# One filter piece's load moved ahead of the LoRA loads, and five rows of statistics moved from VectorE to ScalarE, in a normalised 3x3 convolution on eight cores

## The chip, the cores and the metric

The kernel runs on the eight NeuronCores of one Trainium2 chip, the same program on each. Each core takes one of the eight images and the whole filter. Cores 0 to 3 are one die, 4 to 7 the other. The metric is the device time in microseconds of the slowest core.

## The reference

Input x is 8 x 256 x 80 x 80 in fp32. Per image:

```
g   = group_norm(x, 32 groups, eps 1e-5)          # 8 channels a group, over all 80x80 pixels
out = x + conv3x3(g, W0) + 2 * B . conv3x3(g, A)  # W0: 256x256x3x3, A: rank 8, B: 256x8
```

Since everything is linear, the kernel adds 2 B.A into W0 and does one convolution. The mean and the variance of the 8 channels of a group are needed before any normalised pixel can be multiplied.

## The kernel before

**Data.** The 256 input channels are two halves of 128 partitions, called c = 0 and c = 1. `xs` holds x of one core in fp32; it is loaded in quarters of 20 rows (1600 columns, 800 KB), the last quarter as two loads of 10 rows (400 KB each). `w_full` holds the filter, [128, c, 9 taps, 256]; each half c is loaded in two pieces, taps 0 to 5 (768 KB) and taps 6 to 8 (384 KB), as `W_PARTS` says. The LoRA factors lie in 16 partitions of `common` and come by three small loads (80, 64 and 8 KB) that touch 8 rows each.

**Loads.** All loads are issued by the sync engine (SP) in program order on one queue: the three of LoRA (these wait for a memset of GpSimd, semaphore `zeros_ready`), then the four filter pieces (L307), then the ten pieces of x (L315).

**Start of the filter path.** TensorE makes ten products B.A (L960, called n = 0 to 9, five for each half of the input channels; n = 6 and later wait for the norm below), VectorE merges each into `w_full` (L556). ScalarE takes the sum of squares of each filter piece as it lands (L414, order c0 taps 0 to 5, c0 taps 6 to 8, c1 taps 0 to 5, c1 taps 6 to 8). When all four are there, TensorE adds them over the partitions (L954, "norm product"), VectorE makes a scale for the filter out of it (L688 to L704), and ScalarE and VectorE round the filter to an fp16 high part `w_hi` (L436) and a low part `w_lo` (L710). The norm product stands in TensorE's order between n = 5 and n = 6.

**Statistics.** For each half c, VectorE takes the statistics of the quarters 1 and 3 in pieces of 5 rows, 400 columns (L585, `take_pieces`), ScalarE those of the quarters 0 and 2 in two passes each (L397 the mean, L402 the squares about it, `take_stats`). `bn_aggr` puts the records together (L620 for c = 0, L644 for c = 1), then come sums over the group, the variance (L635, L655), the root on ScalarE (L420), and the scale `row_scale` (L675).

**Convolution.** The 3x3 convolution is a Winograd one along the rows: six points, in six units of two points. VectorE makes the transformed rows `t_rows` (L738, L754), ScalarE rounds them to the fp16 high part of `u` (L460, L450), VectorE makes the low part (L774), and TensorE multiplies (L986). The first unit runs half by half of the input channels: for c = 0, two tile groups of 24 products with `w_hi` and 12 with `w_lo`, 72 in all; then the same for c = 1. The order on each engine is written out by hand.

**The end.** VectorE adds the last unit's products into `xs` (L935), SP stores.

Of the kernel before, what the change touches and what calls it, by code (L numbers as in the profile page):

```python
# [21 lines left out]
BF16 = mybir.dt.bfloat16  # L22
# [4 lines left out]
CH, H, W = 256, 80, 80  # L27
NC = CH // P
# [9 lines left out]
W_PARTS = ((0, 6), (6, 9))  # L38
# [44 lines left out]
QUARTER_ROWS = H // QUARTERS  # L83
QUARTER = QUARTER_ROWS * W
PIECE = 400
PIECES = QUARTER // PIECE

ACT_QUARTERS = (0, 2)
ACT_COLS = ((QUARTER, QUARTER), (QUARTER, QUARTER))
DVE_PIECES = [[(q, piece) for q in range(QUARTERS) for piece in range(PIECES)  # L90
               if q not in ACT_QUARTERS or piece * PIECE >= ACT_COLS[c][ACT_QUARTERS.index(q)]] for c in range(NC)]
CONSTS = 6 + GROUPS_IN_BLOCK + NC * len(ACT_QUARTERS)
RECORDS = [len(ACT_QUARTERS) + 2 * len(DVE_PIECES[c]) for c in range(NC)]

# [18 lines left out]
def build(nc, x, w0t, lora_t, out):  # L113
# [3 lines left out]
    with ExitStack() as ctx:  # L117
        def sb(name, shape, dt):
            return ctx.enter_context(nc.sbuf_tensor(name, shape, dt))

        def sem(name):
            return ctx.enter_context(nc.semaphore(name))


        xs = sb("xs", [P, 2, NC, SLOT_ROWS, W], F32)
# [7 lines left out]
        prod = sb("prod", [P, NC, NJ, PLANE], F32)  # L133
# [42 lines left out]
        lora_junk = t_rows[0:RANK].rearrange("p c t k w -> p (c t k w)").bitcast(BF16)  # L176
        w_junk = w_lo[:].rearrange("p c j t n -> p (c j t n)").bitcast(BF16)
        x_junk = ([u[:, 1, c, hl].rearrange("p t k w -> p (t k w)").bitcast(BF16) for c in range(NC) for hl in range(2)]
                  + [prod[:, c, j, :].bitcast(BF16) for c in range(NC) for j in (4, 5)])

        lora_loaded = sem("lora_loaded")
        w_loaded = [[sem(f"w_loaded{c}{part}") for part in range(2)] for c in range(NC)]
        x_loaded = [[sem(f"x_loaded{c}{q}") for q in range(QUARTERS + 1)] for c in range(NC)]
# [45 lines left out]
        def quarter(c, q):  # L229

            r0 = 1 + q % 2 * QUARTER_ROWS
            return xs[:, q // 2, c, r0:r0 + QUARTER_ROWS, :].rearrange("p h w -> p (h w)")
# [69 lines left out]

        @block.sync
        def _(sp):
            def load_w(c):
                for part, (t0, t1) in enumerate(W_PARTS):
                    sp.dma_start(w_full[:, c, t0:t1, :], w0t[c * P:(c + 1) * P, t0:t1, :]  # L307
                                 ).then_inc(w_loaded[c][part], 16)

            def load_x(c):  # L310


                for n, (half, slot_row, r0, r1) in enumerate(((0, 1, 0, 20), (0, 21, 20, 40), (1, 1, 40, 60),
                                                              (1, 21, 60, 70), (1, 31, 70, 80))):
                    sp.dma_start(xs[:, half, c, slot_row:slot_row + r1 - r0, :].rearrange("p h w -> p (h w)"),  # L315
                                 x_v[c, :, r0 * W:r1 * W]).then_inc(x_loaded[c][n], 16)

            sp.wait_ge(zeros_ready, 1)
            sp.dma_start(lora[0:RANK, 0:LORA_B + CH], lora_t.rearrange("r t n -> r (t n)")).then_inc(lora_loaded, 16)
            sp.dma_start(lora[RANK:2 * RANK, 0:LORA_PART * CH],  # L320
                         lora_t[:, 1:1 + LORA_PART, :].rearrange("r t n -> r (t n)")).then_inc(lora_loaded, 16)
            sp.dma_start(lora[RANK:2 * RANK, LORA_B + CH:LORA_B + 2 * CH], lora_t[:, TAPS * TAPS, :]
                         ).then_inc(lora_loaded, 16)
            for c in range(NC):
                load_w(c)
            for c in range(NC):
                load_x(c)

            def store(half, c):
                sp.dma_start(out_v[c, :, half * HALF_ROWS * W:(half + 1) * HALF_ROWS * W],  # L330
                             xs[:, half, c, 1:HALF_ROWS + 1, :].rearrange("p h w -> p (h w)")
                             ).then_inc(stored, 16)


            for c in range(NC):
                sp.wait_ge(y_done, Y_ENDS_1 + TILE_ROWS * (c + 1))
                store(0, c)

            sp.wait_ge(y_done, Y_B0 + 2 * TILE_ROWS)
            store(1, 0)  # L340

            last_out = out_v[1, :, HALF_ROWS * W:H * W].rearrange("p (t n) -> p t n", t=HALF_TILES)
            last_rows = xs[:, 1, 1, 1:HALF_ROWS + 1, :].rearrange("p (t r) w -> p t (r w)", r=TILE_ROWS)
            for g, (t0, t1, _) in enumerate(LAST_GROUPS):
                sp.wait_ge(y_done, Y_B0 + TILE_ROWS * (PRODS + 1 + g))
                sp.dma_start(last_out[:, t0:t1, :], last_rows[:, t0:t1, :]).then_inc(stored, 16)

            sp.wait_ge(stored, 16 * (NC + 1 + len(LAST_GROUPS)))

        @block.gpsimd  # L350
        def _(pool):
# [9 lines left out]
            for c in range(NC):  # L361
                for n, cols in enumerate(ACT_COLS[c]):
                    nc.gpsimd.memset(stats[:, c, n, 0:1], float(cols)).then_inc(consts_ready, 1)
# [26 lines left out]
        def _(act):  # L390
            def take_stats(c, n, between=lambda: None):

                q, cols, record = ACT_QUARTERS[n], ACT_COLS[c][n], stats[:, c, n, :]
                at = len(ACT_QUARTERS) * c + n
                act.wait_ge(x_loaded[c][q], 16)
                rows = quarter(c, q)[:, 0:cols]
                nc.scalar.activation(x_junk[2 * at][:, 0:cols], rows, ACT.Identity, scale=1.0 / cols,  # L397
                                     accum_out=record[:, 1:2]).then_inc(rec_mean, 1)
                between()

                act.wait_ge(rec_mean, at + 1)
                nc.scalar.activation(x_junk[2 * at + 1][:, 0:cols], rows, ACT.Square, scale=-1.0,  # L402
                                     bias=record[:, 1:2], accum_out=record[:, 2:3]).then_inc(rec_ready, 1)
# [82 lines left out]
            def first_w_hi():  # L486
                act.wait_ge(w_scale_ready, 1)
                round_w(0)

            take_stats(0, 0, first_w_hi)  # L490
            round_w(1)
            take_stats(0, 1)
            round_w(2)
            take_stats(1, 0, lambda: take_root(0))

            act.wait_ge(scale_ready, 1)
# [589 lines left out]
```

## Time and profile before

| | |
|---|---|
| time, median of 3 runs | 189.46 us (189.02 to 189.85) |
| profiled execution, its own time | 188.69 us |
| its span, slowest core (core 3) | 186.9 us |
| spans of the 8 cores | 186.5, 186.9, 186.8, 186.9, 185.3, 186.7, 186.5, 186.6 us |
| TensorE busy | 169.5 us, 91% of the span |
| VectorE busy | 166.5 us, 89% |
| ScalarE busy | 83.0 us, 44% |
| chain that ended last | TensorE 72%, VectorE 15%, DMA 5% |

The span is from the first to the last instruction of a core; the profiled execution's time is 1.8 us over its longest span. In the views below a row gives first the start and then the duration, in us; "[idle ... <- X]" is the time the engine stood still before it, and what ended that.

### The profile page before, as it was taken

The page shows a single profiled execution, that of the slowest core. Times are in us where ns is not written, and L with a number is a line of the kernel's source. Part 1 is how long each engine was busy: PE and PEld are TensorE (multiplying, and loading weights), DVE is VectorE, ACT ScalarE, POOL GpSimd, SP SyncE. Part 2 cuts the span into 40 slices and gives each one's busy share as a digit, 9 for nine tenths or more (in the row PEclk, how much of TensorE's full clock was granted, in tenths as well). Part 3 has the DMA queues.
Part 4 walks back from the last instruction along what each step waited for, and adds up shares of the span by engine and source line. Part 5 has one row for each costly group of instructions (what it writes and reads, how often), then busy time and mean ns, then how long its engine had stood idle before and what let it go on. Part 6 is the DMA issues. An engine that isn't in the chain of part 4 may idle for free.

```text
span 186.9 us, 2353 instructions; the slowest of 8 cores (185.3 to 186.9 us)
## 1 busy us (share of the span) xinstructions
PE 169.5 (91%) x936; PEld 96.4 (52%) x936; DVE 166.5 (89%) x204; ACT 83.0 (44%) x90; POOL 3.5 (2%) x43
## 2 busy tenths in 40 slices
PE   7855917999999999999999999999999999999980
PEld 4312314455555555555555555555555555555570
DVE  3063998899999999999999999999999999999982
ACT  3838887797769564634374080014550111000000
POOL 5000001000000000000000000000000000000000
PEclk9955555699999999999999999999999999999999
DMA  3999998000000000000000000000000000664727
GB/s 74 274 293 330 325 350 290 10 0 0 2 0 0 4 0 0 0 4 0 0 0 4 0 0 2 0 4 0 0 0 0 4 0 0 260 263 182 307 107 288
DMA packets 2938, 15.76 MB, mean 84 GB/s; under 512 B 344, under 2 KB 352, under 8 KB 2528
## 3 DMA queue, kind: packets, MB, share of 16 engines
q1 hardware_dynamic: 2928, 15.62, 24.0%
q8 instruction: 7, 0.11, 0.2%
q14 instruction: 3, 0.02, 0.0%
HBM read 9.07 MB, written 6.55 MB: 84 GB/s over the span
## 4 chain that ended last, share of the span: by engine, by line
PE 72%; DVE 15%; DMA 5%; issue 2%; ACT 2%; SPq 1%; POOL 0%; DVEq 0%; POOLq 0%
PE ps L986 70%; DMA w_full<-w0t_dram 5%; DVE stats L585 4%; DVE xs L935 2%; DVE common L738 1%; DVE t_rows L754 1%; ACT w_lo L414 1%; DVE w_full L556 1%; PE ps L960 1%; DVE w_lo L710 1%; DVE xs L682 1%; ACT u L460 1%; DVE u L774 1%; SPq L307 0%; PE ps L970 0%
## 5 line engine op out<-in xcount | busy, mean ns | idle before, releaser
L986 PE MATMUL ps<-u,w_hi 128*128 128x395 f16 (+3 forms) x588 | 104.7, 333 | 1.5 <-ACT u L460 1.5
L986 PEld LDWEIGHTS ps<-u,w_hi 128*128 128x128 f16 x588 | 57.5, 99 | 44.2 <-issue 3.4
L986 PE MATMUL ps<-u,w_lo 128*128 128x395 f16 (+3 forms) x294 | 53.9, 329 | 0.0
L986 PEld LDWEIGHTS ps<-u,w_lo 128*128 128x128 f16 x294 | 28.6, 98 | 20.2
L472 ACT ACTIVATE prod<-ps,bias,evac_scale 128x800 f32<-128x800 f32 x16 | 15.5, 1013 | 28.1 <-PE ps L986 15.1
L450 ACT ACTIVATE u<-t_rows,row_scale 128x1600 f16<-128x1600 f32 (+1 forms) x12 | 18.2, 1516 | 13.2 <-DVE t_rows L764 9.6
L774 DVE SCALAR_TENSOR_TENSOR u<-t_rows,row_scale,u 128x1600 f16<-128x1600 f32 (+1 forms) x14 | 22.7, 1642 | 1.2 <-ACT u L460 0.7
L738 DVE SCALAR_TENSOR_TENSOR common<-xs 128x1600 f32<-128x1600 f32 (+2 forms) x16 | 22.5, 1403 | 0.0
L556 DVE SCALAR_TENSOR_TENSOR w_full<-ps,w_full 128x512 f32<-128x512 f32 (+1 forms) x10 | 6.0, 632 | 9.9 <-ACT w_lo L414 8.9
L960 PE MATMUL ps<-common 16*128 16x512 f32 (+1 forms) x20 | 12.9, 811 | 0.7 <-DMA common<-lora_dram 0.7
L804 DVE SCALAR_TENSOR_TENSOR xs<-prod,xs 128x800 f32<-128x800 f32 x12 | 11.2, 984 | 0.0
L470 ACT ACTIVATE prod<-ps,evac_scale 128x800 f32<-128x800 f32 x4 | 3.7, 928 | 16.3 <-PE ps L986 16.3
L836 DVE TENSOR_TENSOR xs<-prod,xs 128x1600 f32<-128x1600 f32 x6 | 10.8, 1822 | 0.1
L427 ACT ACTIVATE xs<-xs,neg_mean 128x1600 f32<-128x1600 f32 (+2 forms) x7 | 10.7, 1539 | 0.1
L935 DVE SCALAR_TENSOR_TENSOR xs<-ps,evac_scale,xs 128x400 f32<-128x400 f32 (+2 forms) x20 | 9.3, 542 | 0.6 <-PE ps L986 0.6
L960 PEld LDWEIGHTS ps<-common 16*128 16x128 f32 (+1 forms) x20 | 5.1, 262 | 6.8 <-issue 5.4
L761 DVE SCALAR_TENSOR_TENSOR t_rows<-common 128x800 f32<-128x800 f32 x8 | 7.9, 993 | 0.3
L585 DVE BATCH_NORM_STATS2 stats<-xs 128x6 f32<-128x400 f32 x16 | 8.1, 562 | 0.0
L436 ACT ACTIVATE w_hi<-w_full,w_scale 128x768 f16<-128x768 f32 x8 | 7.2, 924 | 1.8 <-DVE w_full L576 1.7
L754 DVE SCALAR_TENSOR_TENSOR t_rows<-xs,common 128x400 f32<-128x400 f32 (+2 forms) x8 | 7.9, 987 | 0.1
L925 DVE SCALAR_TENSOR_TENSOR xs<-ps,evac_scale,xs 128x800 f32<-128x800 f32 x8 | 7.8, 1045 | 0.1
L764 DVE SCALAR_TENSOR_TENSOR t_rows<-common 128x800 f32<-128x800 f32 x8 | 7.9, 985 | 0.0
(93 smaller groups left out, 99.7 us busy)
## 6 DMA issues: line engine op xcount, KB each, us to landing
xs<-x_dram SPq DMA_DIRECT2D x6, 800.0 KB, 17.8
out_dram<-xs SPq DMA_DIRECT2D x3, 1600.0 KB, 5.7
xs<-x_dram SPq DMA_DIRECT2D x4, 400.0 KB, 19.7
w_full<-w0t_dram SPq DMA_DIRECT2D x2, 768.0 KB, 7.8
out_dram<-xs SPq DMA_DIRECT2D x1, 800.0 KB, 3.6
w_full<-w0t_dram SPq DMA_DIRECT2D x2, 384.0 KB, 8.8
out_dram<-xs SPq DMA_DIRECT2D x1, 480.0 KB, 3.6
out_dram<-xs SPq DMA_DIRECT2D x1, 320.0 KB, 3.1
```

The lines of the kernel that those rows point to most:

```text
L427: nc.scalar.activation(rows, rows, ACT.Identity, bias=neg_mean[:, c:c + 1]).then_inc(act_centred, 1)
L450: nc.scalar.activation(flat(u[:, s % 2, c, 0, tiles_of(g)]), flat(t_rows[:, c, tiles_of(g)]), ACT.Identity, scale=row_scale[:, c:c + 1]).t ...
L472: nc.scalar.activation(dst, src, ACT.Identity, scale=evac_scale[:, j:j + 1], bias=bias[:, SHARE_OF[j], co:co + 1]).then_inc(prod_ready, 1)
L585: nc.vector.bn_stats(stats[:, c, at:at + 2, :].rearrange("p n k -> p (n k)"), quarter(c, q)[:, piece * PIECE:(piece + 1) * PIECE]).then_in ...
L738: nc.vector.scalar_tensor_tensor(out=both_points(common[:, c, tiles], k), in0=two_rows(half, c, near, tiles, k), scalar=scalar, in1=two_ro ...
L754: nc.vector.scalar_tensor_tensor(out=both_points(t_rows[:, c, tiles], k), in0=two_rows(half, c, 0, tiles, k), scalar=A2 * B2, in1=both_poi ...
L774: nc.vector.scalar_tensor_tensor(out=flat(u[:, s % 2, c, 1, tiles_of(g)]), in0=flat(t_rows[:, c, tiles_of(g)]), scalar=row_scale[:, c:c + ...
L804: nc.vector.scalar_tensor_tensor(out=y, in0=plane(part[:, co, :]), scalar=scalar, in1=y, op0=ALU.mult, op1=ALU.add).then_inc(y_done, 1)
L836: nc.vector.tensor_tensor(y, part.rearrange("p c (t w) -> p c t w", w=W), y, ALU.add).then_inc(y_done, 1)
L935: nc.vector.scalar_tensor_tensor(out=y, in0=src, scalar=evac_scale[:, at + row:at + row + 1], in1=y, op0=ALU.mult, op1=ALU.add).then_inc(y ...
L960: nc.tensor.matmul(ps[:, n % 8, 0:cols], lora[0:rows, at:at + P], lora_bb[0:rows, 0:cols], start=True, stop=True).then_inc(delta_ready, 1)
L986: return nc.tensor.matmul(plane(ps[:, bank_of(k, co) + bank, 0:(t1 - t0) * W])[:, :, o0:o1], w[:, ci, UNITS[s][1][k], kw, co * P:(co + 1) ...
```

## The change

Two things are edited. First, SP issues the load of taps 6 to 8 of half c = 0 before everything else, without waiting for `zeros_ready`; the other three filter pieces keep their order behind the LoRA loads. Second, for half c = 1 alone, ScalarE's second statistics record covers 25 rows (2000 columns) instead of 20, and now waits for the first part of quarter 3 as well; VectorE takes seven pieces of that half instead of eight. The scratch that ScalarE's passes write their unused output to is made larger.

```diff
-ACT_COLS = ((QUARTER, QUARTER), (QUARTER, QUARTER))
+
+ACT_COLS = ((QUARTER, QUARTER), (QUARTER, QUARTER + PIECE))
 DVE_PIECES = [[(q, piece) for q in range(QUARTERS) for piece in range(PIECES)
-               if q not in ACT_QUARTERS or piece * PIECE >= ACT_COLS[c][ACT_QUARTERS.index(q)]] for c in range(NC)]
+               if q not in ACT_QUARTERS and QUARTER + piece * PIECE >= ACT_COLS[c][q // 2]]
+              for c in range(NC)]
...
-                  + [prod[:, c, j, :].bitcast(BF16) for c in range(NC) for j in (4, 5)])
+                  + [prod[:, c, 4:6, :].rearrange("p j n -> p (j n)").bitcast(BF16) for c in range(NC) for _ in range(2)])
...
-            def load_w(c):
-                for part, (t0, t1) in enumerate(W_PARTS):
+            def load_w(c, parts):
+                for part in parts:
+                    t0, t1 = W_PARTS[part]
...
+            load_w(0, (1,))
             sp.wait_ge(zeros_ready, 1)
...
-            for c in range(NC):
-                load_w(c)
+            load_w(0, (0,))
+            load_w(1, (0, 1))
             for c in range(NC):
                 load_x(c)
...
                 act.wait_ge(x_loaded[c][q], 16)
-                rows = quarter(c, q)[:, 0:cols]
+                if cols > QUARTER:
+                    act.wait_ge(x_loaded[c][q + 1], 16)
+                r0 = 1 + q % 2 * QUARTER_ROWS
+                rows = xs[:, q // 2, c, r0:r0 + cols // W, :].rearrange("p h w -> p (h w)")
```

On SP's queue, from the first instruction of the program, the loads stood so before (`common` is where the LoRA factors go; a row with x2 or x3 stands for so many alike):

```order
L319 DMA common<-lora_dram 8x2560
L320 DMA common<-lora_dram 8x2048
L322 DMA common<-lora_dram 8x256
L307 DMA w_full<-w0t_dram 128x1536
L307 DMA w_full<-w0t_dram 128x768
L307 DMA w_full<-w0t_dram 128x1536
L307 DMA w_full<-w0t_dram 128x768
L315 DMA xs<-x_dram 128x1600 x3
```

and now they stand so:

```order
L310 DMA w_full<-w0t_dram 128x768
L323 DMA common<-lora_dram 8x2560
L324 DMA common<-lora_dram 8x2048
L326 DMA common<-lora_dram 8x256
L310 DMA w_full<-w0t_dram 128x1536 x2
L310 DMA w_full<-w0t_dram 128x768
L318 DMA xs<-x_dram 128x1600 x3
```

One load of 128x768 elements went from the fifth place to the first. The first large filter piece of half c = 1 is the sixth load in both, with the same loads ahead of it in another order.

On VectorE, the work between the first unit's c = 0 rows and the aggregation of the statistics of c = 1, before (`u` is the fp16 input of the products, BN_STATS is a statistics piece):

```order
L585 BN_STATS stats<-xs 128x6 x2
L738 SCALAR_TENSOR_TENSOR common<-xs 128x800
L754 SCALAR_TENSOR_TENSOR t_rows<-xs,common 128x800
L585 BN_STATS stats<-xs 128x6 x6
L774 SCALAR_TENSOR_TENSOR u<-t_rows,row_scale,u 128x800
L644 BN_AGGR turn_in<-stats 128x2
```

and now:

```order
L592 BN_STATS stats<-xs 128x6 x2
L745 SCALAR_TENSOR_TENSOR common<-xs 128x800
L761 SCALAR_TENSOR_TENSOR t_rows<-xs,common 128x800
L592 BN_STATS stats<-xs 128x6 x5
L781 SCALAR_TENSOR_TENSOR u<-t_rows,row_scale,u 128x800
L651 BN_AGGR turn_in<-stats 128x2
```

One piece of six is gone ahead of the aggregation. On ScalarE the same stretch keeps its order, and its two passes of statistics are longer:

```order
L404 ACTIVATE prod,stats<-xs 128x2000
L457 ACTIVATE u<-t_rows,row_scale 128x800
L409 ACTIVATE prod,stats<-xs,stats 128x2000
L443 ACTIVATE w_hi<-w_full,w_scale 128x768
L508 ACTIVATE evac_scale<-evac_table,w_power 128x14
L434 ACTIVATE xs<-xs,neg_mean 128x1680
L434 ACTIVATE xs<-xs,neg_mean 128x800
L427 ACTIVATE std<-var 128x1
```

The two passes read 2000 columns where they read 1600; what stands behind them, down to the root of the variance, is as it was.

## Rows read from the trace of the kernel before

**Rows 1.** The chain that ended last, core 3: start, us, engine and line

```profile
3.51 10.19 DMA w_full<-w0t_dram
13.70 0.02 issue
13.72 2.41 ACT w_lo L414 x4
...
16.83 2.01 PE ps L960 x2
...
26.34 0.40 DVE turn_in L620
...
46.15 0.64 ACT u L460
46.79 0.05 issue
46.84 2.29 PE ps L986 x12
49.13 0.02 issue
49.15 129.30 PE ps L986 x762
```

**Rows 2.** SP's waits, then single rows of the timeline, core 3

```profile
SPq L319 <- POOL common L352: 0.6, 1, 0.6
1.28 0.39 SPq L319 DMA_DIRECT2D common<-lora_dram  x1
2.59 2.09 SPq L307 DMA_DIRECT2D w_full<-w0t_dram  x4
5.40 6.58 PE L960 MATMUL ps<-common 16*128 16x512 f32 x12 [0.69 <-DMA common<-lora_dram]
...
16.62 1.54 ACT L397 ACTIVATE u<-xs 128x1600 bf16<-128x1600 f32 x1 [0.50 <-DMA xs<-x_dram]
...
27.26 1.54 ACT L397 ACTIVATE prod<-xs 128x1600 bf16<-128x1600 f32 x1 [0.69 <-DMA xs<-x_dram]
```

**Rows 3.** Stretches of core 3: busy times of five engines, TensorE clock, DMA share, GB/s

```profile
0.50:1.50 1.00, 0.38 (x2) 0.28 (x3) 0.22 (x1) 0.77 (x1) 0.76 (x6) 1.00 0.00 0
2.00:3.00 1.00, 1.00 (x6) 0.69 (x5) 0.88 (x3) 0.22 (x2) 0.95 (x20) 1.00 0.56 131
3.00:4.00 1.00, 1.00 (x7) 0.71 (x5) 0.52 (x3) 0.00 (x0) 0.00 (x0) 1.00 0.57 86
5.00:13.00 8.00, 6.58 (x12) 2.59 (x12) 2.82 (x5) 5.11 (x8) 0.00 (x0) 0.73 0.99 277
```

**Rows 4.** The timeline of core 4, the first and last steps of the same path

```profile
12.34 1.48 ACT L414 ACTIVATE w_lo<-w_full 128x1536 bf16<-128x1536 f32 x1 [1.98 <-DMA w_full<-w0t_dram]
31.07 6.47 PE L986 MATMUL ps<-u,w_hi 128*128 128x400 f16 x24 [1.15 <-ACT u L460]
```

**Rows 5.** The timeline of core 7: LoRA products and norm product

```profile
5.46 9.75 PE L960 MATMUL ps<-common 16*128 16x512 f32 x12 [0.74 <-DMA common<-lora_dram]
16.19 0.56 PE L954 MATMUL ps<-squares,ones 128*128 128x6 f32 x2 [0.98 <-ACT w_lo L414]
```

**Rows 6.** The timeline of core 3: statistics of c = 1 up to its first products

```profile
34.70 1.52 ACT L397 ACTIVATE prod<-xs 128x1600 bf16<-128x1600 f32 x1
37.16 2.95 DVE L585 BATCH_NORM_STATS2 stats<-xs 128x6 f32<-128x400 f32 x6
37.27 0.96 ACT L450 ACTIVATE u<-t_rows,row_scale 128x800 f16<-128x800 f32 x1 [0.96 <-DVE t_rows L754]
38.14 1.61 ACT L402 ACTIVATE prod<-xs,stats 128x1600 bf16<-128x1600 f32 x1
40.98 0.39 DVE L644 BATCH_NORM_AGGREGATE turn_in<-stats 128x2 f32<-128x54 f32 x1
44.08 0.20 ACT L420 ACTIVATE std<-var 128x1 f32<-128x1 f32 x1 [0.60 <-DVE var L655]
44.55 0.16 DVE L664 RECIPROCAL root<-std 128x1 f32<-128x1 f32 x1
48.04 1.05 DVE L774 SCALAR_TENSOR_TENSOR u<-t_rows,row_scale,u 128x800 f16<-128x800 f32 x1
```

**Rows 7.** TensorE in the first unit, core 3: the products, then granted clock by stretch

```profile
32.42 5.95 PE L986 MATMUL ps<-u,w_hi 128*128 128x400 f16 x24 [1.15 <-ACT u L460]
38.21 2.20 PE L986 MATMUL ps<-u,w_lo 128*128 128x400 f16 x12
46.84 4.52 PE L986 MATMUL ps<-u,w_hi 128*128 128x400 f16 x24 [0.33 <-ACT u L460]
...
35.00:36.00 1.00, 1.00 (x4) 0.52 0.00 0
36.00:37.00 1.00, 1.00 (x7) 1.00 0.07 16
```

**Rows 8.** TensorE on core 4, one stretch: busy time, granted clock, DMA share, GB/s

```profile
35.00:36.00 1.00, 1.00 (x5) 0.67 0.08 16
```

## The prediction

> **What bounds the kernel now.** I read the chain that ended last first, since it says which stage still decides the end. From 49.15 us on it is nothing but TensorE: 762 products of the convolution in 129.30 us, 0.17 us each, without a wait [rows 1]. Nothing that the change touches lies behind that point, so the whole question is how much earlier this run of products can start. Ahead of 49.15 the chain goes backward through four stages. VectorE's work on c = 1 (aggregation, root, transform) ends in ScalarE's rounding at 46.15. Before it lies the same for c = 0 (aggregation at 26.34). Before that, the filter: ScalarE squares the last two filter pieces from 13.72 on, the norm product follows, and at 16.83 comes the product n = 6. And all of it hangs on a load: the piece c = 1, taps 0 to 5, for which ScalarE waits until 13.70 [rows 1].
>
> Then the start of the timeline, for what happens before 13.70. SP waits 0.6 us for GpSimd's memset before it issues the first LoRA load at 1.28, so it could issue from 0.68 on; the filter pieces are issued from 2.59 [rows 2]. The stretches show the DMA engines idle until 2, and half idle from 2 to 4 (share 0.56 and 0.57, 131 and 86 GB/s), then full from 5 to 13 (0.99, 277 GB/s) [rows 3]. So the loads are at their limit from 5 us on, and there is room only at the very start. The quarters of x keep ScalarE waiting as well, 0.50 us at 16.62 and 0.69 us at 27.26 [rows 2]: they stand behind the filter on the same queue and come sooner only if the filter does.
>
> **Part 1, the early load.** It moves 128 x 768 fp32, 393 KB, from the busy time into the idle start. The three LoRA loads are still issued at about 1.28 (one issue costs SP about 0.4 us, 0.68 + 0.4 is before the memset's end), and three filter issues in place of four stand between them and x. What the load is worth has two bounds.
>
> Upper: all 393 KB are out of the way before the rest would have needed the engines. At 277 GB/s [rows 3] that is 1.42 us less to move ahead of the piece for which ScalarE waits at 13.70.
>
> Lower: the early load simply goes ahead of the LoRA loads and these keep the time and the gaps that they have now. Then the gain is the head start alone, 1.28 - 0.68 = 0.6 us [rows 2], and LoRA starts 1.42 - 0.6 = 0.8 us late.
>
> The half of the engines' time that is idle from 2 to 4 us (about 0.9 us) can be filled by the early load, since the LoRA loads are small and leave gaps; I take the middle, **1.0 us**, with LoRA about 0.5 us late (0 to 0.8).
>
> Is the way from there to the products one for one? Core 4 shows it: there ScalarE got the same filter piece at 12.34, that is 1.38 us before core 3, its first products of the unit started at 31.07, that is 1.35 us before core 3's 32.42 [rows 4, 7], and its span is 185.3 us against 186.9. The stages between, VectorE above all, are packed, so they pass an earlier start on.
>
> What a late LoRA costs: the twelve records of its first six products start at 5.40 and take 6.58 us, part of it at the lower clock, so they end at 12.0 [rows 2]. Started 0.5 us later, with all of the shift paid in time at half clock, they end by 13.0. The norm product, which stands behind them, needs ScalarE's squares, now ready at about 16.2, then at 15.2. Some 2 us of slack hide it on core 3. ScalarE's own squares of LoRA shift by the same 0.5, and it stands idle for 2.8 us before 13.72 now; that hides it too.
>
> The Trainium skill (DMA: Bandwidth & Descriptors, Queues, rings and completion order) says that on each DMA engine descriptors are consumed in ring order. By that rule the early load delays LoRA by its full length less the head start, which is the case of my lower bound; the sum below would come to 1.0 us by it, instead of 1.2. No row of before shows two loads in this order.
>
> **Part 2, the five rows.** VectorE loses one of six pieces ahead of the aggregation of c = 1: 2.95 / 6 = 0.49 us [rows 6]. ScalarE's passes grow by 400 columns. 800 columns take 0.96 us and 1600 take 1.61 [rows 6], so 400 more cost 0.33 us, twice. The first pass is followed by a wait of 0.96 us for VectorE [rows 6], which swallows its 0.33. The second ends 0.33 later: from 38.14 + 1.61 = 39.75 to 40.08 on core 3's present clock. VectorE's aggregation moves from 40.98 to 40.49 [rows 6], so the record is there 0.4 us ahead of it. Next on ScalarE are a rounding, three small things and the root: it was free 0.60 us before the root's start at 44.08 [rows 6], that is at 43.48, and now at 43.81; the variance is there at 43.59. So the root comes 0.27 earlier, not 0.49, and ends at 44.01. But VectorE did not stand waiting for the root: it was centring rows, and took the reciprocal at 44.55 [rows 6], now 44.06. The root is just in time, and VectorE keeps **0.43 to 0.49 us**. The added wait, for the first 10 rows of quarter 3, has the pass at 34.70 behind it [rows 6] and nothing before it that is short: this load is one issue behind the quarter that ScalarE already waits for.
>
> How much of this TensorE can use: on core 3 it stood idle for 0.33 us before c = 1 [rows 7]. The twelve products from 46.84 to 49.13 took 2.29 us [rows 1], at 0.17 each they are 2.04, so another 0.25 went in waiting, the last of it for the low part that VectorE makes at 48.04 to 49.09 [rows 6]. Together 0.58: room for the 0.45. On a core whose products of c = 0 run right up to those of c = 1, only the second 0.25 is there.
>
> **A loss on the way.** TensorE begins the first unit at 32.42 at half clock and is granted the full one at 35.97 (the stretch 35 to 36 has 0.52, the next 1.00) [rows 7]. If the products begin 1.0 us earlier and the clock rises when it did, the half-clock stretch is 4.55 us instead of 3.55 and costs 0.5 us more. Then c = 0 ends at 31.42 + 72 x 0.17 + 4.55 / 2 = 45.9, the twelve products of c = 1 reach the low part at 47.95 and not at 49.15: **1.2 us**. If the clock rises as long after the start as before, VectorE decides: 49.15 - 1.0 - 0.45, 1.45 us. In general TensorE's own side gives 0.68 + d / 2 for an early load worth d (32.42 + 12.24 + 3.55 / 2 + 2.04 = 48.47 at d = 0), VectorE's d + 0.45, and the smaller counts: 1.0 us at d = 0.6, and 1.4 at d = 1.42, or 1.87 there if the clock comes up in step. I take the fixed clock, since the slowest of eight cores sets the time.
>
> **The sum.** 1.0 + 0.45 - 0.25 = 1.2 us. The profiled execution has 188.69 us with a span of 186.9, so I expect a span of about 185.7 and a time of 187.5 for one like it. The median of the runs shown is 0.77 higher than the profiled time; against it the forecast is 189.46 - 1.2 = 188.26, said as 188.3. Changes within 0.5% of it, 0.95 us, can hardly be told from none with this kernel.
>
> **Rivals.**
> *LoRA late on one core.* On core 7 the LoRA products run slowly from the start: 9.75 us from 5.46, ending at 15.21, and the norm product starts at 16.19 [rows 5]. There is 0.98 us of slack, not 4. With LoRA 0.8 us late they end at 16.0 and the norm gains 0.2; with the statistics' 0.25 to 0.45 the core gains about 0.5 us. The slowest core sets the time: 188.9 us. One core of eight did this before; the longer idle time of TensorE before LoRA speaks for it. Chance 0.22. (By the ring order of the page of the Trainium skill named above, LoRA's delay is the 0.8 used here.)
> *The load was hidden anyway.* The DMA engines do not start sooner or the shared memory gives no more at the start, the piece lands at 13.7 as before, and only the statistics count: 0.3 to 0.45 us, 189.05. The idle engines up to 2 us speak against it. Chance 0.11.
> *The clock rises later.* The first unit's clock is granted at a time that I can't derive, and TensorE's pattern of work before it is shifted. Each us of delay costs 0.5. The gain is gone when it rises at about 38.4 instead of 35.97 (31.42 + 12.24 + 7.0 / 2 + 2.04 = 49.2), and at 40.4 the time is 1 us longer: 190.4. The products of core 4 began 1.35 us sooner than core 3's, and its clock came up no later (0.67 in the stretch from 35 to 36) [rows 8]. Chance 0.07.
> The forecast keeps 0.60, with a range of its own of 187.6 to 188.8.
>
> **How the numbers follow.** The range 187.6 to 189.3: below, the upper bounds (1.42 + 0.45 = 1.87); above, the two rivals in which only part of the gain comes, and the scatter of the runs. Left out are the clock's case and the tails, less than 2 in 10. Faster by over 0.5%, below 188.5: most of the forecast's own case, 0.54, and a little of the first rival, 0.02. Slower by over 0.5%: the clock, 0.07. The rest, 0.37, lies between.
>
> **What would show it.** ScalarE's wait for the filter piece ends near 12.7 on most cores, with LoRA's first product at 5.9 (5.4 to 6.2); the aggregation of c = 0 near 25.3; the first unit from 31.4; between the aggregation of c = 1 and that of c = 0 about 0.5 us less than now (14.64 from 26.34 to 40.98 [rows 1, 6]); ScalarE's root without an idle time before it; the run of 762 products from about 47.95. I am wrong if the piece still lands after 13.2, if VectorE waits for ScalarE before the aggregation of c = 1, if one core's norm product follows straight on slow LoRA products, or if TensorE is at half clock beyond 36.5 us.

## The result and the profile after

Beside runs of before the changed kernel has a median of 188.75 us against 189.51: ratio 0.9965, 95% interval 0.9953 to 0.9977. By the ratio it is 0.66 us faster, or 0.35%, which is less than the 0.5% that I had set as the bound, and about half of the forecast 1.2 us. A second group of runs of the same kernel gave 189.06 against 189.28, ratio 0.9992 (0.9973 to 1.0010), a gain of 0.15 us that can't be told from none. So how much the change is worth stays open: the two groups say 0.66 and 0.15 us. All medians and ratios here leave out disturbed runs, of which most groups had one to three between 213 and 218 us (with its one counted, the changed kernel's median is 188.80 us).

The profiled execution itself took 188.87 us with a longest span of 187.1 us (core 7), no better than the 188.69 and 186.9 of before. Engines and chain on its page:

```profile
PE 170.3 (91%) x936; PEld 96.6 (52%) x936; DVE 166.1 (89%) x203; ACT 83.4 (45%) x90; POOL 3.3 (2%) x43
...
PE 77%; DVE 14%; DMA 3%; issue 2%; ACT 1%; SPq 0%; POOL 0%; DVEq 0%; POOLq 0%
```

VectorE has one instruction and 0.4 us less, ScalarE 0.4 us more: the second edit. TensorE's share of the chain went from 72% to 77%. Where the extra comes from shows in the chain that ended last, core 7 (start, us, what), which answers to [rows 1]:

```profile
2.13 5.58 DMA common<-lora_dram
7.75 9.03 PE ps L967 x12
16.78 0.52 PE ps L961 x2
17.30 2.01 PE ps L967 x2
...
46.88 2.30 PE ps L993 x12
...
49.19 129.31 PE ps L993 x762
```

The chain no longer goes back to a filter piece. It goes back to the LoRA loads, and through six LoRA products (twelve records) that take 9 us. The last run of 762 products starts at 49.19, where it was 49.15 on core 3. The timeline of the same core:

```profile
7.75 9.03 PE L967 MATMUL ps<-common 16*128 16x512 f32 x12 [3.03 <-DMA common<-lora_dram]
...
12.64 1.49 ACT L421 ACTIVATE w_lo<-w_full 128x1536 bf16<-128x1536 f32 x1
14.13 0.83 ACT L421 ACTIVATE w_lo<-w_full 128x768 bf16<-128x768 f32 x1
...
16.71 0.59 PE L961 MATMUL ps<-squares,ones 128*128 128x6 f32 x2
...
35.24 1.85 ACT L404 ACTIVATE prod<-xs 128x2000 bf16<-128x2000 f32 x1
37.70 2.47 DVE L592 BATCH_NORM_STATS2 stats<-xs 128x6 f32<-128x400 f32 x5
38.68 1.95 ACT L409 ACTIVATE prod<-xs,stats 128x2000 bf16<-128x2000 f32 x1
41.04 0.36 DVE L651 BATCH_NORM_AGGREGATE turn_in<-stats 128x2 f32<-128x48 f32 x1
44.12 0.20 ACT L427 ACTIVATE std<-var 128x1 f32<-128x1 f32 x1
```

ScalarE starts on the piece on which everything hung at 12.64, without waiting for it (before: 13.65 on this core), and its squares are done at about 15.1. But the norm product starts only at 16.71, without a bracket: TensorE was never idle, it was still at the LoRA products. Before, it had waited for ScalarE on all eight cores; on this one it started at 16.19 [rows 5]. The lower half shows the second edit at work: five pieces, passes of 1.85 and 1.95 us in place of 1.52 and 1.61 [rows 6], and the root on ScalarE without an idle time ahead of it.

Why do the products take 9 us? One weight load each from before (core 3) and after (core 3), LoRA products:

```profile
5.94 0.18 PEld L960 LDWEIGHTS ps<-common 16*128 16x128 f32 x1 [0.24 <-issue]
```

```profile
8.47 0.33 PEld L967 LDWEIGHTS ps<-common 16*128 16x128 f32 x1 [0.52 <-issue]
```

The same load takes 0.18 us and 0.33 us: the full clock of 2.4 GHz, and the half of 1.2. The keep-busy products, sixteen that TensorE makes at the very start only to have work, end at 4.7 us. LoRA came at 5.2 to 5.7 us before, and 6.1 to 7.8 us after.

There is a second thing that the chain of core 7 does not show. Core 6 has nearly the same span (187.05 us against 187.09), and its chain is another one, with a last row of 846 products and not 762:

```profile
31.37 0.64 ACT u L467
32.01 0.25 issue
32.26 145.93 PE ps L993 x846
```

```profile
32.26 6.63 PE L993 MATMUL ps<-u,w_hi 128*128 128x400 f16 x24 [1.15 <-ACT u L467]
```

Its first 24 products take 6.63 us, where the same 24 take 4.23 at full clock: TensorE was at half clock until about 37.1 us. From 32.26 on it never waits for c = 1, so what the second edit gained there is hardly used on this core.

Last, the DMA engines on core 7 after, the stretches of [rows 3] (five engines' busy times, clock, DMA share, GB/s):

```profile
2.00:3.00 1.00, 1.00 (x6) 0.71 (x5) 0.88 (x3) 0.22 (x2) 0.95 (x20) 1.00 0.70 141
3.00:4.00 1.00, 1.00 (x7) 0.73 (x5) 0.52 (x3) 0.00 (x0) 0.00 (x0) 1.00 0.78 268
4.00:5.00 1.00, 0.72 (x4) 0.18 (x2) 0.00 (x0) 0.00 (x0) 0.00 (x0) 1.00 1.05 154
5.00:13.00 8.00, 5.25 (x7) 2.14 (x8) 1.09 (x2) 5.21 (x9) 0.00 (x0) 0.72 0.92 275
```

The stretch from 3 to 4 is filled as hoped (268 GB/s; core 3 before had 86). Averaged over the eight cores, by 5 us 0.63 MB are moved in place of 0.42: 0.21 MB more, of the 0.39 MB that went ahead. By 16 us it is 3.87 against 3.65 MB, so the lead stays; by 32 us it is 8.96 against 8.90, since the rate from 24 to 32 fell from 328 to 314 GB/s.

The following table is the mean over the eight cores, in us, worked out from the timelines of each profile (in brackets the latest core). "LoRA" is the start of its products, "took" how long the records ahead of the norm product run, "slow" on how many cores that is over 9 us, "piece" the start of ScalarE's squares of the c = 1 piece, "x" its first pass over x, "aggr." the aggregations for c = 0 and c = 1. In the rows "norm first" one product fewer stands ahead of the norm, in the row "rounding first" the pass over x stands behind the rounding of the filter on purpose.

| kernel | LoRA | took | slow | piece | norm | x | aggr. 0 | aggr. 1 less aggr. 0 |
|---|---|---|---|---|---|---|---|---|
| before | 5.39 | 7.28 | 1 | 13.36 | 15.90 (16.39) | 16.91 | 26.09 (26.46) | 14.65 |
| changed | 6.74 | 9.11 | 5 | 12.68 | 15.94 (17.13) | 16.44 | 26.17 (27.23) | 14.20 |
| changed, second profile | 6.75 | 9.31 | 6 | 12.47 | 16.07 (16.76) | 16.56 | 26.20 (26.86) | 14.17 |
| statistics alone | 5.45 | 7.36 | 1 | 13.29 | 15.83 (17.26) | 16.91 | 26.14 (27.33) | 14.17 |
| early load alone | 6.44 | 8.79 | 3 | 12.79 | 15.77 (16.46) | 16.66 | 26.09 (26.56) | 14.65 |
| changed, load on ScalarE's queue | 6.49 | 9.05 | 5 | 12.79 | 15.85 (16.19) | 16.85 | 26.10 (26.74) | 14.19 |
| changed, 30 keep-busy products | 7.08 | 6.47 | 0 | 12.56 | 15.13 (15.77) | 16.55 | 25.62 (26.12) | 14.16 |
| the same, second profile | 6.73 | 5.51 | 0 | 12.80 | 15.39 (16.20) | 16.86 | 25.95 (26.33) | 14.19 |
| statistics and 30 products, no early load | 6.67 | 6.30 | 0 | 13.81 | 16.36 (17.36) | 17.19 | 26.56 (27.44) | 14.17 |
| before with 8 keep-busy products | 5.45 | 9.75 | 8 | 13.99 | 16.53 (17.27) | 17.29 | 26.64 (27.35) | 14.67 |
| norm first | 6.46 | 6.94 | 0 | 12.63 | 15.29 (15.96) | 16.69 | 26.48 (27.20) | 14.21 |
| norm first, 30 products | 6.75 | 4.39 | 0 | 12.66 | 15.21 (15.91) | 16.63 | 26.47 (26.99) | 14.18 |
| changed, 30 products, rounding first | 7.11 | 6.83 | 0 | 12.63 | 15.24 (15.60) | 17.99 | 25.58 (26.01) | 14.17 |
| changed, one tap early | 6.28 | 8.99 | 5 | 12.41 | 15.77 (16.19) | 16.73 | 26.11 (26.71) | 14.18 |

Two cautions on this table. Each row is one execution. Where the loads stand as before (before, statistics alone, before with 8 keep-busy products, no early load) the piece comes at 13.29 to 13.99 and the aggregation of c = 0 at 26.09 to 26.64, so a difference of half a microsecond between two rows is not yet an effect; what holds on every core, such as who waits for whom, is the firmer evidence. And with 30 keep-busy products "LoRA" is not when the loads arrive: on five cores of the first profile, on four of the second and on all eight without the early load the LoRA products start straight behind the keep-busy ones, with no idle time between them.

### The profile page after: what moved, and what is told of

It reads as the page before. It is cut to its first block, busy times and chain, and to the rows that moved or that the text cites. A ratio compares the mean times of both kernels' runs of the same rounds, so it can differ in the third digit from the quotient of the medians.

```text
span 187.1 us, 2353 instructions; the slowest of 8 cores (185.3 to 187.1 us)
## 1 busy us (share of the span) xinstructions
PE 170.3 (91%) x936; PEld 96.6 (52%) x936; DVE 166.1 (89%) x203; ACT 83.4 (45%) x90; POOL 3.3 (2%) x43
## 4 chain that ended last, share of the span: by engine, by line
PE 77%; DVE 14%; DMA 3%; issue 2%; ACT 1%; SPq 0%; POOL 0%; DVEq 0%; POOLq 0%
PE ps L993 70%; PE ps L967 6%; DVE stats L592 3%; DMA common<-lora_dram 3%; DVE xs L942 2%; DVE common L745 1%; DVE t_rows L761 1%; DVE w_full L563 1%; DVE w_lo L717 1%; DVE xs L689 1%; ACT u L467 1%; DVE u L781 1%; PE ps L977 0%; PE ps L961 0%; POOL common L356 0%
## 5 line engine op out<-in xcount | busy, mean ns | idle before, releaser
L993 PE MATMUL ps<-u,w_hi 128*128 128x395 f16 (+3 forms) x588 | 103.1, 330 | 2.6 <-ACT u L467 2.6
L993 PEld LDWEIGHTS ps<-u,w_hi 128*128 128x128 f16 x588 | 56.8, 98 | 44.5 <-ACT u L467 2.4
L479 ACT ACTIVATE prod<-ps,bias,evac_scale 128x800 f32<-128x800 f32 x16 | 15.5, 1016 | 28.1 <-PE ps L993 15.1
L967 PE MATMUL ps<-common 16*128 16x512 f32 (+1 forms) x20 | 15.4, 947 | 3.0 <-DMA common<-lora_dram 3.0
L967 PEld LDWEIGHTS ps<-common 16*128 16x128 f32 (+1 forms) x20 | 5.9, 306 | 10.7 <-issue 7.0
L811 DVE SCALAR_TENSOR_TENSOR xs<-prod,xs 128x800 f32<-128x800 f32 x12 | 11.2, 986 | 0.0
L717 DVE SCALAR_TENSOR_TENSOR w_lo<-w_full,w_scale,w_hi 128x768 f16<-128x768 f32 x8 | 7.7, 1005 | 0.0
```

The source lines that it names most:

```text
L479: nc.scalar.activation(dst, src, ACT.Identity, scale=evac_scale[:, j:j + 1], bias=bias[:, SHARE_OF[j], co:co + 1]).then_inc(prod_ready, 1)
L717: nc.vector.scalar_tensor_tensor(out=w_part(w_lo, n), in0=g_tile(n), scalar=w_scale[:], in1=w_part(w_hi, n), op0=ALU.mult, op1=ALU.subtrac ...
L811: nc.vector.scalar_tensor_tensor(out=y, in0=plane(part[:, co, :]), scalar=scalar, in1=y, op0=ALU.mult, op1=ALU.add).then_inc(y_done, 1)
L967: nc.tensor.matmul(ps[:, n % 8, 0:cols], lora[0:rows, at:at + P], lora_bb[0:rows, 0:cols], start=True, stop=True).then_inc(delta_ready, 1)
L993: return nc.tensor.matmul(plane(ps[:, bank_of(k, co) + bank, 0:(t1 - t0) * W])[:, :, o0:o1], w[:, ci, UNITS[s][1][k], kw, co * P:(co + 1) ...
```

## The experiments

**Each edit alone.** The statistics without the early load put all four filter loads behind LoRA again:

```diff
-            load_w(0, (1,))
             sp.wait_ge(zeros_ready, 1)
...
-            load_w(0, (0,))
+            load_w(0, (0, 1))
             load_w(1, (0, 1))
```

> Only the second edit: the loads stand as before, the five rows of statistics are moved. Theory: the early load pays little because LoRA comes late, so the statistics alone give most of the 0.7 us: 0.25 to 0.45 us faster than before (ratio 0.9976 to 0.9987), LoRA's first product at 5.2 to 5.7 us, aggregation of c = 1 0.45 us nearer to that of c = 0. Rival (the load gave everything, the statistics nothing, since ScalarE's longer passes eat the gain): ratio 1.000.

Measured: 188.89 us, ratio 0.9989 (0.9973 to 1.0004). The distance between the aggregations fell from 14.65 to 14.17 us, 0.48, as worked out, but the interval reaches from a gain of 0.5 us to none. The opposite, the early load without the statistics:

```diff
-ACT_COLS = ((QUARTER, QUARTER), (QUARTER, QUARTER + PIECE))
+ACT_COLS = ((QUARTER, QUARTER), (QUARTER, QUARTER))
```

> Only the first edit: the early load, with the statistics as before. Theory: ScalarE gets the filter piece 0.5 to 1.2 us sooner on every core, but LoRA's products start at 6.1 to 7.8 us, run at half clock on most cores (9.75 us for the twelve records) and the norm product stands straight behind them on the slowest core, so the time is 0 to 0.4 us under before (ratio 0.998 to 1.000). Rival (the early load is worth its 1 us and the statistics cost something): ratio 0.995.

Measured: 189.35 us, ratio 1.0008 (0.9994 to 1.0022). The piece came 0.57 us sooner on the mean (12.79), LoRA 1.05 later (6.44), and the norm product only 0.13 sooner. The slow products were on three cores, not on most as I had expected; on those three, among them the two with the longest spans, the norm product stands straight behind them. The aggregation of c = 0 stands where it was, 26.09. The early load alone is worth nothing that can be measured; the rival that it is worth its 1 us is out.

**Is it the clock?** Thirty keep-busy products in place of sixteen:

```diff
-EARLY_BANK, EARLY_PRODUCTS = 7, 16
+EARLY_BANK, EARLY_PRODUCTS = 7, 30
```

> The changed kernel with 30 instead of 16 of the products that only keep TensorE busy at the very start, so that it does not stand idle from 4.7 us until LoRA comes. Theory (the late LoRA costs so much because its products find TensorE at half clock): the twelve records take 5.5 to 7 us instead of 9.75, the norm product waits for ScalarE's squares again, and the time is 0.5 to 1.0 us under the changed kernel, near 188.0. Rival (the lateness of the loads alone is the cost, the clock is not): no difference from the changed kernel, 188.8.

Measured: 188.50 us, ratio 0.9959 (0.9944 to 0.9974); again, in another group:

> The changed kernel with 30 keep-busy products once more, beside its own control. Theory: as in the first run of it, ratio 0.995 to 0.997 against before. Rival (the first run of it was luck, and it is no better than the changed kernel): 0.998 to 1.000.

188.47 us, ratio 0.9956 (0.9931 to 0.9981). The LoRA products start no sooner than in the changed kernel, but they take 6.5 and 5.5 us on the mean, on no core over 9, and the norm product comes at 15.13 and 15.39 instead of 15.94 and 16.07. The slowest core of the second of these profiles, core 2, whose first product follows at 6.13, shows the wait at the norm back:

```profile
6.13 5.07 PE L967 MATMUL ps<-common 16*128 16x512 f32 x12
...
15.14 0.56 PE L961 MATMUL ps<-squares,ones 128*128 128x6 f32 x2 [3.94 <-ACT w_lo L421]
...
17.38 1.54 ACT L404 ACTIVATE u<-xs 128x1600 bf16<-128x1600 f32 x1 [2.38 <-DMA xs<-x_dram]
18.91 0.92 ACT L443 ACTIVATE w_hi<-w_full,w_scale 128x768 f16<-128x768 f32 x1
19.86 1.02 DVE L717 SCALAR_TENSOR_TENSOR w_lo<-w_full,w_scale,w_hi 128x768 f16<-128x768 f32 x1 [1.36 <-ACT w_hi L443]
```

It shows what is late next, too: the first rounding of the filter stands behind ScalarE's wait for x, and VectorE waits 1.36 us for it. In time the step down from the changed kernel is 0.1 us by the ratios of the first pair (0.9965 and 0.9959) and 0.7 by those of the second (0.9992 and 0.9956). The pairs come from different groups of runs, and in both the intervals overlap, so the 0.5 to 1.0 us that I expected is not shown; the traces carry the mechanism, the times do not.

Two controls. Does it need the early load?

> No early load, the loads as before; the statistics moved; 30 keep-busy products. Theory (keeping TensorE busy is worth something only with the early load, since without it the norm product waits for ScalarE by 1 to 5 us anyway): like the statistics alone, ratio 0.998 to 0.9995, norm product at 15 to 16.5 us. Rival (the gain of the 30 products has nothing to do with the early load): as good as the run beside it with the early load, 0.996.

189.16 us, ratio 0.9983 (0.9966 to 1.0000): like the statistics alone, and its norm product, at 16.36, waits for ScalarE on all cores. The second run of 30 products with the early load stood in the same group of runs. Against it the piece comes 1.0 us later (13.81 and 12.80), the norm product as well (16.36 and 15.39), the aggregation of c = 0 0.6 us later, and by the ratios the time is 0.5 us longer, though the intervals overlap. So the early load does move the norm product by about what the sum gave it, once the LoRA products are out of the way. And does half clock alone do harm? Before, with 8 keep-busy products:

```diff
-EARLY_BANK, EARLY_PRODUCTS = 7, 16
+EARLY_BANK, EARLY_PRODUCTS = 7, 8
```

> The kernel before with 8 instead of 16 keep-busy products at the start: LoRA on time, its products at half clock. Theory (half clock alone is hidden by the slack of 1 us, it needs the late LoRA as well): the twelve records take 9.75 us on most cores, end at about 15.2, the norm product still waits for ScalarE's squares, and the time is within 0.2 us of before. Rival (half clock at this place costs by itself): 0.5 us or more slower.

189.36 us, ratio 1.0008 (0.9993 to 1.0022). On its core 7:

```profile
5.62 9.75 PE L960 MATMUL ps<-common 16*128 16x512 f32 x12 [2.61 <-DMA common<-lora_dram]
...
17.27 0.56 PE L954 MATMUL ps<-squares,ones 128*128 128x6 f32 x2 [1.90 <-ACT w_lo L414]
```

All eight cores take 9.75 us, and the norm product still waits for ScalarE, by 0.77 us or more. The piece itself came 0.6 us later in this profile than in that of before, with the same loads; with it at its old place some 0.1 to 0.2 us of wait would be left. So half clock is hidden while LoRA is on time, but only just; it takes the late LoRA and the half clock together.

**Why is LoRA late?** The early load on ScalarE's queue, so that SP's begins with LoRA:

```diff
-            load_w(0, (1,))
             sp.wait_ge(zeros_ready, 1)
...
         def _(act):
...
+            t0, t1 = W_PARTS[1]
+            act.dma_start(w_full[:, 0, t0:t1, :], w0t[0:P, t0:t1, :]).then_inc(w_loaded[0][1], 16)
             act.wait_ge(consts_ready, CONSTS)
```

> The changed kernel with the early load issued by ScalarE on its own queue, SP's queue beginning with LoRA. Theory A (LoRA is late because it stands behind the early load in the same rings): LoRA's first product is back at 5.2 to 5.9 us, its products at full clock, time 188.0. Theory B (the engines and the memory are shared, whichever queue it is): LoRA as late as in the changed kernel, 6.1 to 7.8 us, time 188.8.

189.03 us, ratio 0.9988 (0.9974 to 1.0003). LoRA starts at 6.49, 1.1 us late, with its own queue empty ahead of it. So theory A is out, and standing in the same queue is at most 0.25 us of the 1.35 (6.74 less 6.49). The DMA packets in the traces show where the rest goes. The packets of the first LoRA load (10 KB each) start at 2.33 us on the mean of all cores before, at 3.59 in the changed kernel and at 3.53 here, about when the early load's own packets run out (the last of them end at 3.6 to 4.5 us). LoRA waits for the early load's packets on the shared engines, whichever queue issued them. The Trainium skill (DMA: Bandwidth & Descriptors, Issuing engines are not separate DMA queues) says that loads of different engines run on the same 16 DMA engines and interleave. This run agrees that the engines are shared.

Then a third of the bytes, tap 8 alone (128 KB) in front, taps 6 and 7 as a load of their own in the old place:

```diff
-            load_w(0, (1,))
+            sp.dma_start(w_full[:, 0, 8:9, :], w0t[0:P, 8:9, :]).then_inc(w_loaded[0][1], 16)
             sp.wait_ge(zeros_ready, 1)
...
             load_w(0, (0,))
+            sp.dma_start(w_full[:, 0, 6:8, :], w0t[0:P, 6:8, :]).then_inc(w_loaded[0][1], 16)
...
-                act.wait_ge(w_loaded[c][part], 16)
+                act.wait_ge(w_loaded[c][part], 32 if c == 0 and part == 1 else 16)
```

> The changed kernel (16 keep-busy products) with only one of the three taps, 128 KB, loaded first; the two others of that piece follow at the place that the piece had before, as a load of their own. Theory (LoRA is late by the bytes ahead of it, less the head start): LoRA's first product at 5.4 to 6.0 us instead of 6.1 to 7.8, the norm product waits for ScalarE's squares on most cores, and the time is between before and the changed kernel or a little better, 188.7 to 189.2. Rival (any load ahead delays LoRA by 1 us or more, whatever its size): LoRA's first product after 6.3 us.

188.30 us, ratio 0.9937 (0.9913 to 0.9960), one of the two best. But not for my reason: LoRA starts at 6.28, 0.9 us late, five cores have slow products, and the aggregation of c = 0 is at 26.11 on the mean, as before. Going by bytes less the head start it should hardly have been late. By the packets its first load is not: it starts at 2.45 on the mean, 0.12 later than before. It is the second LoRA load (64 KB) that ends at 5.04 instead of 3.86; on five of the cores its packets take about 2 us each, where they took 0.6 to 0.8 on every core before. Why they do is open. In its profile little is better than in the changed kernel's: the norm product is 0.17 us sooner, and the latest aggregation comes at 26.71 against 27.23. The time rests on five runs, and what made them faster stays open.

**Other ways round the wait.** The norm product ahead of the sixth LoRA product instead of behind it:

```diff
-                if n == MERGES + 1:
+                if n == MERGES:
...
-            for n in range(MERGES + 1):
+            for n in range(MERGES):
                 merge(n)
             take_w_scale()
+            merge(5)
+            lo_w(0)
             merge(6)
-            lo_w(0)
-            merge(7)
             take_pieces(0, range(2))
+            merge(7)
+            take_pieces(0, range(2, PIECES))
             merge(8)
-            take_pieces(0, range(2, PIECES))
             merge(9)
```

> The changed kernel with the norm product ahead of the sixth LoRA product instead of behind it, and VectorE's sixth merge and first filter rounding moved behind and ahead to suit. Theory (the norm product stands behind slow LoRA products): one product less, 1.7 us at half clock, stands before it, so it waits for ScalarE's squares again on every core, though LoRA is as late and the clock as low as in the changed kernel; the time falls by 0.3 to 0.8 us against the changed kernel run beside it. Rival (the next limit, the first quarter of x, stands at the same place): under 0.2 us.

189.17 us, ratio 0.9994 (0.9982 to 1.0006), beside 0.9992 (0.9973 to 1.0010) for the changed kernel in this group:

> The changed kernel once more, unaltered, for comparison with the other runs of this group: ratio 0.995 to 0.998, LoRA's first product after 6 us and the norm product straight behind slow products on some cores. Rival (it was only by luck of one chip that it was faster than before at all): 1.000.

The unaltered kernel missed its 0.995 to 0.998, and the rival's 1.000 lies inside its interval. Its profile repeats the mechanism: LoRA's first product at 6.75, slow products on six cores, the norm product straight behind them on seven. With the norm first, the norm product waits for ScalarE again and comes at 15.29, 0.78 sooner than in the kernel beside it, but the aggregation of c = 0 comes at 26.48, 0.28 later. From the norm to the aggregation it is 11.2 us in place of 10.1: one product and one merge more now lie behind the norm, with one rounding ahead of them. My edit moved the cost, it did not remove it. The time came out as the rival said, under 0.2 us, but not for its reason (the first quarter of x). With 30 keep-busy products as well:

> The same with 30 products at the start as well, so both remedies together. Theory: the two remove the same wait, so they don't add: within 0.3 us of the better of the two alone, about 188.2 to 188.5. Rival (each has a wait of its own): 0.5 us better than either.

188.91 us, ratio 0.9981 (0.9968 to 0.9994), norm at 15.21, aggregation at 26.47: not the sum of the two. Its aggregation is later than with the 30 products alone (25.62 and 25.95), and so is its time by the ratios (0.9959 and 0.9956), though the intervals overlap; it missed the 188.2 to 188.5 that I expected.

What did follow from the trace of the 30 products is to take the rounding out from behind the wait for x. This kernel keeps the 30 products:

```diff
-            take_stats(0, 0, first_w_hi)
+            first_w_hi()
+            take_stats(0, 0)
             round_w(1)
```

> The changed kernel with 30 keep-busy products and, on ScalarE, the first rounding of the filter ahead of the first pass over the first quarter of x instead of behind it. Theory (with LoRA's wait gone, what holds VectorE is the rounding that stands behind ScalarE's wait for x, at 16 to 17.5 us, which the early load hardly moves): the rounding starts at about 17 instead of 18.1 us, VectorE's wait for it goes, and the time falls 0.2 to 0.5 us below the run with 30 products alone. Rival (the later passes of statistics then hold the aggregation): no gain or a loss.

188.08 us, ratio 0.9932 (0.9908 to 0.9956), five runs: 1.3 us under before by the ratio, and 0.4 by the medians under the 30 products beside it, whose interval (0.9931 to 0.9981) overlaps. On its core 6, the slowest:

```profile
17.41 0.94 ACT L443 ACTIVATE w_hi<-w_full,w_scale 128x768 f16<-128x768 f32 x1 [2.03 <-DVE w_scale L712]
18.25 1.52 ACT L404 ACTIVATE u<-xs 128x1600 bf16<-128x1600 f32 x1
18.80 1.01 DVE L718 SCALAR_TENSOR_TENSOR w_lo<-w_full,w_scale,w_hi 128x768 f16<-128x768 f32 x1
```

The rounding starts as soon as the scale is there, and VectorE's wait is gone. From norm to aggregation it is 10.34 us on the mean, against 10.56 in the profile of the 30 products beside it, so the step has a trace behind it, of 0.2 us, and no clear time. With the one-tap kernel it is the fastest of all; the two can't be told apart.

## Why the prediction was half right

**What was right.** The measured 188.8 lies in the range, the sign is right, and the last run of products still takes 129.3 us. Part 2 came out as worked out, up to the aggregation and the root: one piece of 0.49 us less, 0.33 us more for each of ScalarE's passes, the first swallowed by the wait behind it, no wait for the record, the root just in time. The two aggregations moved 0.45 us closer together (14.65 to 14.20). The filter piece came at 12.68 on the mean, 12.13 to 13.61 where I had said near 12.7 on most cores.

**The step that failed** is in part 1: "LoRA about 0.5 us late (0 to 0.8)", and with it "Some 2 us of slack hide it". LoRA came 1.35 us late on the mean, up to 2.3 (core 7, 5.46 to 7.75). My upper bound took the lateness for a matter of ring order, the early load's length less its head start, 0.8 us. Putting the load on another queue left 1.1 us of it, and a third of the bytes 0.9. And I charged the shift "in time at half clock" only to the part after the clock falls. In fact TensorE then had a longer idle time between the keep-busy products and LoRA, 1.4 us and more in place of 0.5 to 1.0. Four of eight cores had the half clock through all twelve records (9.75 us) and core 7 through all but the first two; over all cores they end at 15.8 on the mean instead of 12.7. Of the wait of 4.3 us that the norm product had on core 3 nothing was left, and it stood behind them on seven cores of eight, which was one of my signs of being wrong. The term of 1.0 us for the early load was worth nothing at the norm product (15.94, was 15.90), and the aggregation of c = 0 stood at 26.2, not near 25.3. What the sum had left over was part 2. That the time fell into the range all the same is in part luck: the range was wide enough for the rivals, and its upper part held a case in which only half of the change worked.

**The rival** "LoRA late on one core" had the mechanism, core 7's slow products without slack, and its price of 188.9 is close to the measured 188.8. I gave it 0.22, since one core of eight had shown it. The trace of before had more: TensorE's idle time ahead of LoRA was the very thing that the change would make longer.

**The third rival**, the clock of the first unit, came in part. I had called it a sign of being wrong if TensorE was at half clock beyond 36.5 us. Before, that was so on core 7 alone (until about 36.8 us, by the length of its first 24 products). In the changed kernel it lasts until about 36.9 on core 1 and 37.1 on cores 0 and 6, though their first units start 0.1 to 0.4 us later than before and not sooner. From first product to last, all eight cores of before take 149.1 us. After, it is 148.6 to 148.8 on six cores, which is the whole of part 2, but 149.0 on cores 0 and 6: there the clock takes 0.4 us of it back. In the second profile of the changed kernel it does so on core 3, the slowest (149.2 us). On core 7 of the first the clock was full from the first product, and TensorE then waited 1.46 us for c = 1, so the longest span would have been the same without it; but the gain of part 2 does not reach every core.

**Not foreseen, of less weight.** Only 0.21 of the 0.39 MB were ahead by 5 us, and the first quarter of x came 0.47 us sooner (16.91 to 16.44), not the 1.0 of the early load. As the rounding stands behind it, that alone would have kept VectorE from the full 1.0; no run separates the two.

**What stays open.** The size of the change's gain (0.66 or 0.15 us), when the clock of the first unit rises and whether the change moves that, and why the one-tap kernel is as fast as it is.

## What to carry to other kernels

Filling idle DMA time at the start is not free: a small load that shares the engines with a large one comes later, by more than the large one's bytes account for, and what hangs on the small load must be followed to its end. When an edit lengthens an engine's idle time ahead of a stage, price that stage at TensorE's half clock on every core, not at the clock that the trace of before happened to show. And two waits that end in the same place pay only when both are removed: here the early load moved the norm product only together with the keep-busy products (15.1 and 15.4 us), and either of them without the other left it at 15.8 to 16.4.

## What the runs showed of the hardware that was not expected

- With 8 keep-busy products (they end 2.3 to 2.6 us before LoRA) all eight cores made the LoRA products at half clock, 9.75 us. With 16 and an idle time of 0.5 to 1.0 us one core of eight did; with 16 and 1.4 to 3.0 us, four did and a fifth nearly so (9.03 us); with 30, none, and the shortest took 4.99 us.
- A load on a queue of its own was held up as much as one behind the large load in the same queue: the first LoRA packets start at 3.53 and 3.59 us, against 2.33 with nothing ahead.
- The granted clock in the rows can read 1.00 where the work was at half clock. On core 3 after, from 8 to 11 us, the column says 1.00 while each weight load takes 0.33 us; core 7 of before has a mean clock of 0.992 and LoRA products that take 9.75 us; core 0 after has 1.00 from 33 to 37 us, with a product every 0.33 us. The duration of a weight load is the surer sign.
- The Trainium skill (TensorE: Matmul & The Clock Gate, What you observe) describes the same short product changing from a slow to a fast pace under sustained work. The keep-busy products show it: sixteen in a row start 0.21 us apart, and on core 2 of the second run with thirty they start 0.11 us apart from 4.20 us on.
